# Fourth layer's attention: two biases and one copy out of PSUM from VectorE to ScalarE

### What does this kernel compute?

```python
h = input @ W
e = leaky_relu((h[:M] @ a_src)[:, None] + (h @ a_dst)[None, :], negative_slope=ALPHA)
valid = (adj[:M] > 0) & (h.sum(axis=1) != 0)[None, :]
att = softmax(where(valid, e, NEG), axis=1)
att = where(valid, att, 0.0)
L = valid.sum(axis=1)
top = att.max(axis=1)
attention = where(att >= THR, att, 0.0) * L[:, None]
attention = where((top > THR)[:, None], attention, 0.0)
h_prime = attention @ h
return elu(h[:M] + h_prime)
```

### What was edited?

Only with `gated`: VectorE ends its work on the biases with the minimum `negm`, and ScalarE computes the two biases from it, ahead of the first exponentials of the row tile. ScalarE instead of VectorE copies the row tile's accumulated sums from PSUM into `st`, and its total beside them.

```diff
@@ -1075,6 +1075,7 @@
                 sem(n) for n in ("loaded", "vals_in", "valid_ok", "part_ok", "small", "off_ok", "high_ok", "low_ok", "sum_ok",
                                  "thr_ok", "kept_ok", "turned", "dve_out", "act_out",
                                  "mult", "count_ok", "acc_ok", "st_ok"))
+            negm_ok = sem("negm_ok")
             neg_in = [sem(f"neg_in{r}") for r in range(NS)]
             maskt_in = [sem(f"maskt_in{r}") for r in range(2)]
             st_out = [sem(f"st_out{r}") for r in range(2)]
@@ -1130,11 +1131,15 @@
                     dve.wait_ge(part_ok, (t + 1) * QN)
                     step(nc.vector.tensor_reduce(top[:, one], part[:, t], AX.X, ALU.max))
                     step(nc.vector.tensor_scalar(zn[:, one], top[:, one], sc[:, 0, one], -1.0, ALU.add, ALU.mult))
-                    step(nc.vector.scalar_tensor_tensor(negm[:, one], zn[:, one], SLOPE, zn[:, one], ALU.mult,
-                                                        ALU.min))
-                    nc.vector.tensor_tensor(off[:, 0, one], sc[:, 0, one], negm[:, one], ALU.add)
-                    nc.vector.scalar_tensor_tensor(off[:, 1, one], sc[:, 0, one], SLOPE, negm[:, one], ALU.mult,
-                                                   ALU.add).then_inc(off_ok, 1)
+                    if gated:
+                        nc.vector.scalar_tensor_tensor(negm[:, one], zn[:, one], SLOPE, zn[:, one], ALU.mult,
+                                                       ALU.min).then_inc(negm_ok, 1)
+                    else:
+                        step(nc.vector.scalar_tensor_tensor(negm[:, one], zn[:, one], SLOPE, zn[:, one], ALU.mult,
+                                                            ALU.min))
+                        nc.vector.tensor_tensor(off[:, 0, one], sc[:, 0, one], negm[:, one], ALU.add)
+                        nc.vector.scalar_tensor_tensor(off[:, 1, one], sc[:, 0, one], SLOPE, negm[:, one], ALU.mult,
+                                                       ALU.add).then_inc(off_ok, 1)
 
                 def add_up(t):
                     one = slice(t, t + 1)
@@ -1177,12 +1182,8 @@
                     dve.wait_ge(acc_ok, t + 1)
                     if t >= 2:
                         dve.wait_ge(st_out[t % 2], 16 * (t // 2))
-                    if gated:
-                        nc.vector.tensor_copy(st[:, t % 2, P + T:], total[:, t:t + 1])
-                        nc.vector.tensor_copy(st[:, t % 2, :P + T], acc[:, t % 2, :P + T]).then_inc(st_ok, 1)
-                    else:
-                        nc.vector.tensor_copy(st[:, t % 2, P:P + 1], total[:, t:t + 1])
-                        nc.vector.tensor_copy(st[:, t % 2, :P], acc[:, t % 2, :P]).then_inc(st_ok, 1)
+                    nc.vector.tensor_copy(st[:, t % 2, P:P + 1], total[:, t:t + 1])
+                    nc.vector.tensor_copy(st[:, t % 2, :P], acc[:, t % 2, :P]).then_inc(st_ok, 1)
 
                 dve.wait_ge(loaded, 48)
                 nc.vector.memset(zero[:], 0.0)
@@ -1200,14 +1201,34 @@
                         take(GPQ * n + 2)
                     if n + AHEAD_MAX < NQ:
                         largest(n + AHEAD_MAX)
-                    if n % QN == 1 and n > QN:
+                    if not gated and n % QN == 1 and n > QN:
                         collect(n // QN - 1)
-                collect(T - 1)
+                if not gated:
+                    collect(T - 1)
 
             @blk.scalar
             def _(act):
+                def offsets(t):
+
+                    one = slice(t, t + 1)
+                    act.wait_ge(negm_ok, t + 1)
+                    nc.scalar.activation(off[:, 0, one], negm[:, one], ACT.Identity, bias=sc[:, 0, one])
+                    nc.scalar.activation(off[:, 1, one], sc[:, 0, one], ACT.Identity, bias=negm[:, one],
+                                         scale=SLOPE).then_inc(off_ok, 1)
+
+                def collect(t):
+
+                    act.wait_ge(acc_ok, t + 1)
+                    act.wait_ge(thr_ok, t + 1)
+                    if t >= 2:
+                        act.wait_ge(st_out[t % 2], 16 * (t // 2))
+                    nc.scalar.copy(st[:, t % 2, P + T:], total[:, t:t + 1])
+                    nc.scalar.copy(st[:, t % 2, :P + T], acc[:, t % 2, :P + T]).then_inc(st_ok, 1)
+
                 def weigh(n):
                     t = n // QN
+                    if gated and n % QN == 0:
+                        offsets(t)
                     act.wait_ge(off_ok, t + 1)
                     if n >= 2:
                         act.wait_ge(sum_ok, n - 1)
@@ -1235,8 +1256,12 @@
                         weigh(n + AHEAD_EXP)
                     if n >= -1 and GPQ * n + 2 < NGR and (GPQ * n + 2) % GBK not in dve_groups:
                         take(GPQ * n + 2)
+                    if gated and n % QN == 1 and n > QN:
+                        collect(n // QN - 1)
                     if n % QN == 2 and n > QN:
                         store(n // QN - 1)
+                if gated:
+                    collect(T - 1)
                 store(T - 1)
 
             @blk.tensor
```

### What does the profiler show before the change?

The page is one execution under the profiler, slowest core; times in us unless marked ns, Lnnn a source line. Parts: engine busy times, 40 slices in busy tenths (PEclk is TensorE's granted clock), DMA queues, the critical chain, the costliest instruction groups (busy, mean ns, idle before and its releaser), DMA issues. The chain is left out here.

```text
span 11005.3 us, 304562 instructions
## 1 busy us (share of the span) xinstructions
PE 9486.8 (86%) x112903; PEld 7077.0 (64%) x112904; DVE 9644.3 (88%) x10951; ACT 5151.6 (47%) x4385; POOL 3.6 (0%) x7
## 2 busy tenths in 40 slices
PE   2999999998099999999999999929999838888883
PEld 1999999998044444444444444429999828888883
DVE  5988888888688888888988888879999779999996
ACT  3666666653011111111111111129999828888883
POOL 0000000000000000000000000000000000000000
PEclk6999999999599999999999999969999959999996
DMA  9999999974311111111111111133333337777774
GB/s 322 279 276 274 275 272 273 276 202 119 125 34 32 33 33 33 33 33 33 33 33 33 34 34 32 32 128 102 100 101 100 99 109 152 153 153 152 152 153 115
DMA packets 1947290, 1364.61 MB, mean 124 GB/s; under 512 B 1671090, under 2 KB 1804722, under 8 KB 1911732
## 3 DMA queue, kind: packets, MB, share of 16 engines
q1 hardware_dynamic: 1919924, 1332.95, 47.3%
q10 hardware_dynamic: 26752, 23.54, 0.7%
HBM read 748.00 MB, written 204.47 MB: 87 GB/s over the span
## 5 line engine op out<-in xcount | busy, mean ns | idle before, releaser
L821 PE MATMUL p_rowv<-p_hot,p_parts 128*128 x16920 | 3811.8, 380 | 133.7 <-issue 72.4
L821 PEld LDWEIGHTS p_rowv<-p_hot,p_parts 128*128 128x128 bf16 x16920 | 1601.5, 98 | 2280.7 <-issue 499.3
L896 DVE TENSOR_TENSOR p_best<-p_rowv,p_best x2050 | 2507.0, 1223 | 312.2 <-PE p_rowv L821 266.5
L873 ACT ACTIVATE p_order<-p_count,p_turn 128x512 bf16<-128x512 f32 x1032 | 681.1, 686 | 3584.4 <-PE p_count L812 3584.2
L536 PE MATMUL p_s_acc<-p_s_rhs,p_s_m 128*128 128x66 bf16 x49152 | 2155.7, 193 | 2.7 <-issue 2.5
L500 DVE SCALAR_TENSOR_TENSOR p_s_m<-p_s_negs,p_s_d,p_s_mask 128x1024 bf16<-128x1024 f32 x1536 | 1881.9, 1280 | 220.7 <-PE p_s_acc L536 213.6
L1275 PE MATMUL p_acc<-p_vals,p_wT 128*128 128x128 f32 x16384 | 2040.9, 279 | 0.5 <-ACT p_wT L1224 0.5
L1275 PEld LDWEIGHTS p_acc<-p_vals,p_wT 128*128 128x128 f32 x16384 | 1952.5, 195 | 1.5 <-ACT p_wT L1224 0.8
L536 PEld LDWEIGHTS p_s_acc<-p_s_rhs,p_s_m 128*128 128x128 bf16 x49152 | 1884.2, 97 | 3.2 <-issue 3.2
L887 DVE TENSOR_SCALAR p_hot<-p_order,p_turn 128x1024 bf16 x2820 | 1312.2, 480 | 220.4 <-issue 192.3
L531 PE MATMUL p_s_acc<-p_s_rhs,p_s_mask 128*128 128x132 bf16 x12288 | 1409.5, 222 | 0.0
(11 more groups left out here) (209 smaller groups left out, 4045.7 us busy)
## 6 DMA issues: line engine op xcount, KB each, us to landing
p_neg<-negn SPq DMA_DIRECT2D x512, 512.0 KB, 4.0
p_s_raw<-in_adj SPq DMA_DIRECT2D x220, 1024.0 KB, 5.2
negn<-p_s_neg SPq DMA_DIRECT2D x220, 512.0 KB, 4.1
p_s_rhs<-rhs SPq DMA_DIRECT2D x512, 214.0 KB, 3.2
p_o_raw<-in_adj SPq DMA_DIRECT2D x36, 1024.0 KB, 9.8
negn<-p_o_neg SPq DMA_DIRECT2D x36, 512.0 KB, 7.4
p_s_negs<-rows SPq DMA_DIRECT2D x8, 2048.0 KB, 11.2
rhs<-p_o_r SPq DMA_DIRECT2D x4, 3168.0 KB, 11.5
```

The source lines that it names most:

```text
L821: last = nc.tensor.matmul(rowv[:, bass.ds(s % ROWS, 1), h].rearrange("p a c -> p (a c)"), parts[:, part, pair * 2 + side], hot[:, side, ba ...
L896: nc.vector.tensor_tensor(cols_, rowv[:, bass.ds((s + ROWS - LAG) % ROWS, 1)].rearrange("p a h c -> p (a h c)"), cols_, ALU.max).then_inc( ...
```

### How fast was the old version?

| what | before |
|---|---|
| time, median of 3 runs | 11012.48 us (11010.44 to 11016.58) |
| profiled execution, its own time | 11007.09 us |
| profiled execution, span | 11005.3 us |
| TensorE matmul busy | 9486.8 us (86%) |
| VectorE busy | 9644.3 us (88%) |
| ScalarE busy | 5151.6 us (47%) |
| mean granted TensorE clock | 0.940 |

### Faster or slower?

Change in run time: -0.31%.

| what | before | after |
|---|---|---|
| time, median of 7 runs | 11012.48 us (11002.81 to 11016.58) | 10976.49 us (10974.0 to 10981.89) |
| ratio to before | | 0.9969, 95% interval 0.9958 to 0.9981 |
| span of the profiled execution | 11005.3 us | 10973.6 us |
| steady row tile on VectorE, fourth layer | 28.40 us | 27.82 us |
| from the last row tile's maximum to its last store | 62.7 us | 65.1 us |

The kernel is 36.0 us faster by the medians; the interval of the ratio is 21 to 46 us. The profiled executions differ by 31.7 us.

What follows compares the result with a forecast made beforehand. The prediction took VectorE to bound the fourth layer's attention: 0.27 us (biases) and 0.33 us (sums) make 0.60 us a row tile, 38 us for 64. So 11012.5 - 38 = 10974 us, range 10960 to 10992.

Steps and rivals of the forecast that it cites:

- VectorE sets the pace in this stage, and TensorE can follow a faster one: Fourth layer's attention: VectorE busy 198.54 of 200 us, TensorE 174.48, so a pace 2% higher fits TensorE.
- The biases cost VectorE 0.27 us a row tile, the copies 0.33 us, read from starts: VectorE's row tile, fourth layer's attention: large passes start earlier by 0.27 us without wait and biases, 0.33 us without copies.
- ScalarE takes the work without being late: Fourth layer's attention: four short operations, estimated 1.2 us a row tile, fit ScalarE's waits of 4.7 us each.
- The way to the other side: ScalarE, each row tile: two table loads make it the limit, some 28 us, time about 11045 us; slower had chance 0.04.
- Nothing of the head or the tail of the stage changes by more than a microsecond: Start and end of the fourth layer's attention: each was to change by at most a microsecond.
- The sum: Fourth layer's attention: 0.60 us a row tile, 38 us for 64 of them, taken from 11012.5 us, giving 10974 us.

### Why was the prediction right?

I forecast 10974 us, in a range of 10960 to 10992 us, with faster as by far the likeliest; the kernel took 10976.49 us against 11012.48 us before. **The main cause of the gain is that VectorE, which sets the pace of the fourth layer's attention, starts its large passes earlier twice in each row tile, 0.58 us in all: the steady row tile fell from 28.40 to 27.82 us.** When VectorE did the moved operations again beside ScalarE, the row tile was 28.40 us and the time 11013.59 us, so that the gain is all VectorE's.

*VectorE sets the pace in this stage, and TensorE can follow a faster one.* Right. VectorE was busy for 198.54 of 200 us before and for 198.72 of 200 us after, TensorE for 174.48 and then 178.32.

*The biases cost VectorE 0.27 us a row tile, the copies 0.33 us, read from starts.* Right within 0.02 us. With the biases alone moved the row tile was 0.26 us shorter (28.14 us), with the copies alone 0.32 us shorter (28.08 us). The durations would have told more than there was: the four operations last 0.16, 0.15, 0.15 and 0.35 us, 0.81 us together, but all of them except the first bias start before the record of the one ahead ends. The Trainium skill, "Vector Engine (DVE) Microarchitecture Reference", section 5.2, gives VectorE 1.0417 ns a column and about 75 ns an instruction after overlap in the queue; the trace agrees for the small operations, whose starts are 0.07 us apart, and an estimate by that page for the copy of 192 columns is 0.275 us, where the trace has 0.26 us from its start to the next one's. Part of the 0.27 us is no operation at all: the first bias started 0.20 us behind the minimum that it waited for, where an operation that doesn't wait starts 0.07 us behind it, so by these starts the wait for VectorE's own result had cost 0.13 us a row tile. No run took that wait away alone.

*ScalarE takes the work without being late.* Right, and mis-sized on the safe side. I estimated 1.2 us a row tile; it held ScalarE for 0.81 us (0.51 us for the biases, 0.30 us for the copies). The first exponential starts 0.24 us later behind the minimum (0.70 us after its start, 0.46 us before), where I had said 0.2. With ScalarE's four operations doubled the row tile was still 27.81 us.

*The way to the other side: a table load for the biases and one back, in each row tile.* It did not come. The groups of ScalarE's instructions from 8985 to 10850 us after hold one load for the whole stage, as before:

```profile
L1235 ACT ACT_TABLE_LOAD x1 | 1.3, 1283 | 0.0
```

The Trainium skill, "ScalarE: Activation LUTs", section on table sets, says that cheap functions such as copy and identity are in every set; this trace agrees, with 128 Identity operations among 512 exponentials and one load.

*Nothing of the head or the tail of the stage changes by more than a microsecond.* This step failed for the tail, which is the time from the last row tile's maximum on VectorE (the end of its passes for the largest scores) to the last store: it took 62.7 us before and 65.1 us after, 2.4 us more. I had looked at what was moved there and not at who sets the pace there. After the last pass for the largest scores TensorE does: it is busy for 61.26 of 62.70 us before and for 64.31 of 65.20 us after. The length of the tail is above all what TensorE has left at that point, 669 weight loads before and 703 after. Whether the change caused that stays open. One row tile earlier TensorE had fewer left after the change than before (952 against 969 loads), and with the biases alone moved, or the copies alone, it had 671 left and the tail took 62.9 us. Nor does ScalarE's larger load explain it: TensorE did not wait for ScalarE in the tail after the change, and with ScalarE's four operations doubled it waited 0.9 us, had 673 loads left, and the tail was 64.2 us, shorter and not longer. Each of these is a single profiled execution, and what decides TensorE's place at the last maximum was not tried.

*The sum.* 0.60 us times 64 row tiles made 38 us. That let all 64 row tiles pay, but what leaves VectorE saves time only while VectorE sets the pace. The traces have 34.9 us in the 60 row tiles between the fourth maximum and the last, 0.58 us each; the tail is 2.4 us longer and all else 0.8 us. The medians differ by 36.0 us. The mechanism was right and the sum 2 us too high by the medians, 6 us by the spans. That it came so near by the medians is in part luck, since their difference is itself only known to lie between 21 and 46 us.

### What carries over to other kernels?

Where one engine has no idle time through a stage and the others have some in each round, the price of a small operation on it is the distance between the starts of its neighbours, with the wait for its own result in it, and moving the operation off saves just that, times the rounds; ask then only whether the receiving engine has idle time at the place where the operation falls. Look at head and tail by themselves: when the pace-setting engine runs out of its work another one takes over, and what was taken off the first saves nothing there. Here TensorE was busy for 98% of the last 62.7 us, and the saving lay in the row tiles ahead of them.

### What did the runs show that I had not expected?

The short operations were cheaper on ScalarE than I had put them: from start to next start 0.09 us for the copy of one column, 0.21 us for the copy of 192 columns out of PSUM (VectorE: 0.26 us), 0.20 us for the first bias. The large passes did not change with who did the small ones: the threshold pass took 2345 ns at the median before and 2346 ns after.

The row tile's length is a far finer measure than the time of the kernel. It repeats from one row tile to the next (28.40 to 28.41 us before; 27.81 to 27.82 us after, but for the last one, 28.17 us), while single runs of the kernel before spread from 10997.16 to 11020.37 us; the parts of 0.26 and 0.32 us could be told apart by it though the intervals of their two ratios overlap.
